# A graph network's first attention layer: target rows added by the gathering DMA, masks written first

## The chip, the core and the metric

The kernel runs on one core of a Trainium2 chip. Its engines work side by side, each through its own queue of instructions, and wait for each other on semaphores: TensorE (PE; its weight loads are PEld), VectorE (DVE), ScalarE (ACT), GpSimd (POOL) and SyncE (SP), which issues plain DMAs. GpSimd issues the indirect ones, which gather table rows by index. The metric is the device time of one execution in microseconds (us), as the median of several runs.

## The reference

There are 3125 nodes with 256 features and 50000 edges, sorted by target. A gated convolution and a normalisation come first. Then two attention layers (4 heads of 128, then 1 head of 256) follow, each with a loop edge on every node. This is the part that the change touches:

```python
def _gatv2_conv(x, src, dst, eattr, Wl, Wr, We, att, bias, concat):
    xl = (x @ Wl).reshape(N, H, C)
    xr = (x @ Wr).reshape(N, H, C)
    e = (eattr @ We).reshape(-1, H, C)
    m = xl[src] + xr[dst] + e
    score = jnp.sum(jax.nn.leaky_relu(m, NEG_SLOPE) * att, -1)
    smax = jax.ops.segment_max(score, dst, num_segments=N)
    ex = jnp.exp(score - smax[dst])
    denom = jax.ops.segment_sum(ex, dst, num_segments=N)
    alpha = ex / (denom[dst] + 1e-16)
    out = jax.ops.segment_sum(alpha[:, :, None] * xl[src], dst, num_segments=N)
    out = out.reshape(N, H * C) if concat else out.mean(axis=1)
    return out + bias
```

## The kernel before, in words

Nodes are cut into 26 tiles of 128 (`NT`), edges into 416 steps (`STEPS`) of up to 128 edges whose targets all lie in one tile. A table made at the start (`setup`) holds for each step and edge the source and target row (`k["idx"]`), the target's place in its tile (`k["dl"]`), and for each step its tile's number (`k["tile_i"]`). The stages follow each other with a barrier between: `setup`; `gated_steps` (416 steps of the gated convolution); `gated_nodes`; `project` (layer 1: both products of all nodes, written to the tables `d_xl1` and `d_xr1` in HBM); `attention_steps` (layer 1, 416 steps); `attended_nodes` (division, bias, statistics); `project` and `attention_steps` for layer 2; `last_nodes`.

`attention_steps` is a pipeline in program order: at step i each engine does what is due of steps i to i-5, and waits on semaphores. For step i, GpSimd gathers 128 source rows of 2 KB (`xl`) and, in layer 1, 128 target rows (`xr`) into rings of 8 slots; both reads of indices go through a copy of four steps' indices (`ix`; `dl` likewise), made by GpSimd every fourth step. TensorE turns both into the messages `m_ps`, four quarters (`K`) of 128 columns each: source rows transposed, target rows transposed on top (L1204), the edge part added (L1210). ScalarE makes a scaled copy (`slope`, L1239) and VectorE the leaky maximum (`leaky`, L1309). Two steps later TensorE multiplies it with the attention vector, broadcast over all 128 outputs (L1185, fp32, two passes in the trace for each of four heads), and adds -1e30 for all other targets, a matmul of `cold` with the scaled identity `bigi` (L1187). VectorE takes the maximum (L1291), makes the next `cold`, and finds the new lowest value and by how much to fade the older sums (`low`, `fade`, L1303 and L1306). ScalarE keeps `low` (L1243), makes the exponentials of each head (L1247) and copies their transposes (L1253), which TensorE turns (L1228) and then multiplies with the source rows still in `xl` (L1220). VectorE adds the result to the running sums `k["acc"]`, faded (L1282). In TensorE's queue a step reads: scores and masks of step i-2, messages of step i, sum of step i-4, turns of step i-3.

VectorE and ScalarE need a step's tile number in a register. The helper `Numbers` (L121 to L126) loads eight of them every eighth step. In layer 2 there is one head of two quarters, and target rows come from tiles kept in SBUF by matmul (L1209) instead of a gather; its code is the same function.

`attended_nodes` takes each of the 26 tiles through four products with the reciprocal of `k["den"]` plus bias (L838) and its statistics (L844), all on VectorE. In `project`, ScalarE copies the left product from PSUM to `k["acc"]` (L962), whence SyncE writes it to `d_xl1`; VectorE adds the edge mean to the right one (`xre`), and GpSimd adds both (L994) for the score of the loop edge.

## Time and profile before

| | us |
|---|---|
| median of 3 runs | 4170.2 (4169.53 to 4171.05) |
| profiled execution | 4168.47 |
| its span, first to last instruction | 4166.7 |
| mean granted clock of TensorE | 0.958 of full |
| TensorE busy | 3667.4 (88%) |
| VectorE busy | 3154.4 (76%) |
| ScalarE busy | 2040.7 (49%) |
| GpSimd busy | 1914.7 (46%) |
| packets of the software queue (q0) | 32.3% of 16 DMA engines' span |

Busy times are sums over the whole span; stages differ, so what counts for a change is the stage it lies in. Starts are given in us from the first instruction. A row of the timeline may merge several instructions of one kind (its count stands at the end); matmuls are pipelined and their ends modelled, so the distance between starts tells more than a duration. A granted clock of 1.00 is TensorE's upper level, 2.4 GHz, and 0.50 the lower.

### The profile page before, as it was taken

Reading aid. Unit: us, or ns where it says so; the run is one execution under the profiler, and the core shown is the slowest. Engines: PE = TensorE matmul, PEld = TensorE weight load, DVE = VectorE, ACT = ScalarE, POOL = GpSimd, SP = SyncE. Lnnn points to the kernel's source line nnn. Section 1 sums busy time; section 2 is a strip of 40 time slices with the busy share of each in tenths; the row PEclk is TensorE's granted clock in tenths of the full one; section 3 lists DMA queues with packets and bytes.
Section 4 is the critical chain, followed back from the end, with each engine's and each line's share of the span. In section 5 each row is a group of like instructions: output and inputs, shape, how many; then the busy total and the mean of one; then the engine's idle time right before and its main releaser. Section 6 shows DMA issues by size and latency. Waiting matters only on the chain. (4 is left out here: it accounts for less than half of the span.)

```text
span 4166.7 us, 98438 instructions
## 1 busy us (share of the span) xinstructions
PE 3667.4 (88%) x27944; PEld 3104.6 (75%) x27944; DVE 3154.4 (76%) x10860; ACT 2040.7 (49%) x8592; POOL 1914.7 (46%) x2525
## 2 busy tenths in 40 slices
PE   5599999999958799999999999999746998999990
PEld 1366666666633699999999999999635888888880
DVE  4566666666677677777777777777776888888887
ACT  0133333333313566666666666666523555555550
POOL 0544444444433555555555555555246555555543
PEclk9799999999979999999999999999878999999995
DMA  5544444444422444444444454444300333333331
GB/s 192 141 124 116 124 116 123 117 122 118 121 52 110 140 139 141 140 140 140 140 141 140 141 141 140 140 140 140 79 18 30 105 105 105 104 107 104 106 95 35
DMA packets 242723, 486.49 MB, mean 117 GB/s; under 512 B 72622, under 2 KB 122634, under 8 KB 242224
## 3 DMA queue, kind: packets, MB, share of 16 engines
q0 software_dynamic: 120384, 383.36, 32.3%
q1 hardware_dynamic: 111110, 83.98, 6.9%
q10 hardware_dynamic: 10730, 13.14, 0.9%
q8 instruction: 234, 3.83, 0.4%
q14 instruction: 265, 2.17, 0.2%
HBM read 448.28 MB, written 32.04 MB: 115 GB/s over the span
## 5 line engine op out<-in xcount | busy, mean ns | idle before, releaser
L1170 POOL DMA_INDIRECT t_xl<-d_xl,t_ix x832 | 791.2, 951 | 1031.8 <-PE banks L1220 869.7
L1185 PE MATMUL banks<-t_leaky,att_col 128*128 128x128 f32 x4992 | 830.6, 289 | 0.0
L1220 PE MATMUL banks<-t_xl,t_exps_t 128*128 128x128 f32 (+1 forms) x4160 | 739.7, 309 | 94.8 <-ACT t_exps_t L1253 94.6
L1185 PEld LDWEIGHTS banks<-t_leaky,att_col 128*128 128x128 f32 x4992 | 722.2, 191 | 45.0
L1247 ACT ACTIVATE t_exps<-banks,t_low 128x128 f32<-128x128 f32 x2080 | 729.8, 366 | 0.2
L1239 ACT ACTIVATE t_slope<-banks 128x512 f32<-128x512 f32 (+1 forms) x832 | 410.0, 493 | 647.5 <-PE banks L1210 642.2
L1204 PE MATMUL banks<-ident,t_xl 128*128 128x128 f32 x2496 | 697.4, 279 | 28.9 <-DMA t_xr<-d_xr,t_ix 15.8
L1282 DVE SCALAR_TENSOR_TENSOR acc<-acc,t_fade,banks 128x128 f32 (+1 forms) x2080 | 662.0, 368 | 1.0 <-issue 0.3
L1309 DVE TENSOR_TENSOR t_leaky<-banks,t_slope 128x512 f32<-128x512 f32 (+1 forms) x832 | 463.1, 557 | 250.8 <-ACT t_slope L1239 249.5
L1220 PEld LDWEIGHTS banks<-t_xl,t_exps_t 128*128 128x128 f32 x4160 | 529.5, 192 | 122.7 <-ACT t_exps_t L1253 117.9
L682 DVE TENSOR_TENSOR g_z<-banks,g_xw 128x512 f32<-128x512 f32 x416 | 287.7, 692 | 348.5 <-PE banks L632 348.3
L1210 PE MATMUL banks<-t_ea,we 128*128 128x128 bf16 x2496 | 548.5, 220 | 0.0
L621 POOL DMA_INDIRECT g_xw<-d_xw,g_ix x416 | 396.2, 952 | 189.9 <-issue 95.6
L665 ACT ACTIVATE g_rt<-banks 128x256 f32<-128x256 f32 x416 | 159.4, 383 | 647.0 <-PE banks L641 647.0
L1170 POOL DMA_INDIRECT t_xr<-d_xr,t_ix x416 | 393.2, 945 | 139.6 <-issue 139.6
L1187 PE MATMUL banks<-bigi,t_cold 128*128 128x128 bf16 x2080 | 456.2, 219 | 0.0
L1291 DVE TENSOR_REDUCE t_top<-banks 128x4 f32<-128x512 f32 (+1 forms) x832 | 405.3, 487 | 65.2 <-PE banks L1187 64.6
L1204 PE MATMUL banks<-ident,t_xr 128*128 128x128 f32 x1664 | 454.7, 273 | 0.0
L632 PE MATMUL banks<-wee,g_eat 128*128 128x512 f32 x832 | 427.0, 595 | 28.0 <-DMA g_eat<-in_ea64t 28.0
L1247 ACT ACTIVATION_READ_ACCUMULATOR t_exps<-banks,t_low 128x1 f32 x2080 | 431.4, 207 | 0.0
L648 PE MATMUL banks<-w,g_rt 128*128 128x256 f32 x1664 | 428.2, 380 | 0.0
L1204 PEld LDWEIGHTS banks<-ident,t_xl 128*128 128x128 f32 x2496 | 351.3, 141 | 55.1 <-issue 16.9
(191 smaller groups left out, 6716.8 us busy)
## 6 DMA issues: line engine op xcount, KB each, us to landing
t_dlb<-d_dl SPq DMA_DIRECT2D x104, 256.0 KB
g_eat<-in_ea64t SPq DMA_DIRECT2D x416, 32.0 KB, 2.2
t_xl<-d_xl,t_ix POOLq DMA_INDIRECT x832, 3.3
t_ea<-d_ea SPq DMA_DIRECT2D x208, 36.0 KB
d_xw<-s_xws SPq DMA_DIRECT2D x26, 256.0 KB
g_xw<-d_xw,g_ix POOLq DMA_INDIRECT x416
d_xl<-acc SPq DMA_DIRECT2D x26, 256.0 KB
d_xr<-p_xr SPq DMA_DIRECT2D x26, 256.0 KB
```

The source lines that it names most:

```text
L632: nc.tensor.matmul(edge_ps[:, i.slot(2)], eat[:, i.slot(RING)], k["wee"][:], start=True, stop=True).then_inc(edge_made, 1)
L648: nc.tensor.matmul(o, rt[:, j.slot(2), c * P:(c + 1) * P], k["w2"][:, c], start=(c == 0), stop=False)
L1170: nc.gpsimd.indirect_dma_start(out=rows[:, i.slot(RING)], out_offset=None, in_=k[f"d_x{side}{layer}"], in_offset=at).then_inc(landed[i.slo ...
L1185: nc.tensor.matmul(o, w["att_col"][:, c:c + 1].to_broadcast((P, P)), leaky[:, j.slot(4), c * P:(c + 1) * P], start=(c == h * ch // P), sto ...
L1187: last = nc.tensor.matmul(o, cold[:, j.slot(4)], k["bigi"][:], start=False, stop=True, skip_group_check=True)
L1204: nc.tensor.matmul(o, rows[:, i.slot(RING), cols], k["ident"][:], is_transpose=True, start=(r == 0), stop=False, skip_group_check=True)
L1210: last = nc.tensor.matmul(o, w["we"][:, cols], ea[:, i.k // IRING % 2, i.k % IRING], start=False, stop=True, skip_group_check=True)
L1220: last = nc.tensor.matmul(sum_ps[:, j.slot(2), cols], exps_t[:, j.slot(2), h * P:(h + 1) * P], xl[:, j.slot(RING), cols], start=True, stop ...
L1239: nc.scalar.activation(slope[:, i.slot(2)], m_ps[:, i.slot(2), 0:W], ACT.Copy, scale=SLOPE).then_inc(slope_made, 1)
L1247: last = nc.scalar.activation(exps[:, j.slot(2), cols], wide_ps[:, j.slot(2), cols], ACT.Exp, bias=low[:, j.slot(2), h:h + 1], accum_out=s ...
L1282: last = nc.vector.scalar_tensor_tensor(row, row, fade[:, j.slot(4), h:h + 1], sum_ps[:, j.slot(2), cols], ALU.mult, ALU.add)
L1309: nc.vector.tensor_tensor(leaky[:, i.slot(4)], m_ps[:, i.slot(2), 0:W], slope[:, i.slot(2)], ALU.max).then_inc(leaky_made, 1)
```

## The change

In the first attention layer the target rows are no longer gathered to a ring of their own: a second indirect DMA, issued four steps behind (`ADD`), adds them onto the source rows in `xl`, which has 16 slots now. TensorE transposes the sum once. The weighted sum thus also runs over the target's own row; so the running sums begin with both products of the loop edge (`project`), and `attended_nodes` takes the target's row off again, times den / (den + 1e-16), with new work on SyncE (26 loads of rows), ScalarE (four scalings a tile) and GpSimd (one subtraction a tile). In both layers the masks go ahead of the scores: one matmul of `cold` with a `bigi` that repeats for all heads, and then the scores on top. In all three loops of steps the indices and places are read straight from their tables, without GpSimd's copies.

The diff, cut to its core (allocations of tiles and semaphores and the unchanged ends of hunks are left out):

```diff
 def setup
                 nc.gpsimd.affine_select(out=k["bigi"][:], in_=k["bigi"][:], compare_op=ALU.not_equal, fill=BIG,
-                                        base=0, pattern=[[-1, P]], channel_multiplier=1).then_inc(consts, 1)
+                                        base=0, pattern=[[0, HEADS], [-1, P]], channel_multiplier=1).then_inc(consts, 1)
...
 def gated_steps
-                    half = i.k // IRING % 2
-                    if i.k % IRING == 0:
-                        if i.back(2 * IRING).live:
-                            pool.wait_ge(msg_made, i.back(IRING + 1).done)
-                        nc.gpsimd.tensor_copy(dl[:, half], k["dl"][:, bass.ds(i.s, IRING)])
-                        nc.gpsimd.tensor_copy(ix[:, half], k["idx"][:, bass.ds(i.s, IRING), :]).then_inc(ix_ready, 1)
-                        pool.wait_ge(ix_ready, i.turns(IRING))
-                        nc.gpsimd.nop(nofuse=True)
...
-                    at = bass.IndirectOffsetOnAxis(ap=ix[:, half, i.k % IRING, 0:1], axis=0)
+                    at = bass.IndirectOffsetOnAxis(ap=k["idx"][:, i.s, 0:1], axis=0)
...
 def attended_nodes
                 sp.dma_start(bias[:], a["cb1"].to_broadcast((P, W))).then_inc(loaded, 16)
+                for t in range(NT):
+                    if t >= 4:
+                        sp.wait_ge(scaled, t - 3)
+                    sp.dma_start(xr[:, t % 4], k["d_xr1"][t * P:(t + 1) * P, :]).then_inc(xr_in[t % 4], 16)
...
+                act.wait_ge(shares, 1)
+                for t in range(NT):
+                    act.wait_ge(xr_in[t % 4], 16 * (t // 4 + 1))
+                    if t >= 2:
+                        act.wait_ge(divided, t - 1)
+                    for h in range(HEADS):
+                        cols = slice(h * HID, (h + 1) * HID)
+                        last = nc.scalar.activation(off[:, t % 2, cols], xr[:, t % 4, cols], ACT.Identity,
+                                                    scale=k["den"][:, t, h:h + 1])
+                    last.then_inc(scaled, 1)
...
+                pool.wait_ge(loaded, 16)
+                for t in range(NT):
+                    pool.wait_ge(scaled, t + 1)
+                    nc.gpsimd.tensor_tensor(off[:, t % 2], bias[:], off[:, t % 2], ALU.subtract).then_inc(based, 1)
...
+                for t in range(NT + 1):
+                    if t < NT:
+                        dve.wait_ge(based, t + 1)
                         for h in range(HEADS):
+                            last = nc.vector.scalar_tensor_tensor(k["acc"][:, t, cols], k["acc"][:, t, cols],
+                                                                  whole[:, t * HEADS + h:t * HEADS + h + 1],
+                                                                  off[:, t % 2, cols], ALU.mult, ALU.add)
                         last.then_inc(divided, 1)
...
 def project (layer 1)
-                        nc.scalar.copy(tile_of(k["acc"], j.s, W), xl_ps[:, j.slot(2), 0:W]).then_inc(l_taken, 1)
+                            nc.scalar.copy(xls[:, j.slot(2)], xl_ps[:, j.slot(2), 0:W]).then_inc(l_taken, 1)
...
-                        nc.vector.tensor_tensor(xre[:, j.slot(2)], xr[:, j.slot(2)], w["ebias"][:], ALU.add).then_inc(xre_made, 1)
+                            nc.vector.tensor_tensor(tile_of(k["acc"], j.s, W), xl_ps[:, j.slot(2), 0:W], xr[:, j.slot(2)],
+                                                    ALU.add).then_inc(xre_made, 1)
...
 def attention_steps
-    RING = 8
+    RING = 16 if layer == 1 else 8
+    ADD = 4
...
-                        for c, side in enumerate("lr"[:3 - layer]):
-                            at = bass.IndirectOffsetOnAxis(ap=ix[:, half, i.k % IRING, c:c + 1], axis=0)
-                            rows, landed = (xl, xl_in) if side == "l" else (xr, xr_in)
-                            nc.gpsimd.indirect_dma_start(out=rows[:, i.slot(RING)], out_offset=None, in_=k[f"d_x{side}{layer}"],
-                                                         in_offset=at).then_inc(landed[i.slot(RING)], 16)
-                every_step(body, U, STEPS, 0)
+                        at = bass.IndirectOffsetOnAxis(ap=k["idx"][:, i.s, 0:1], axis=0)
+                        nc.gpsimd.indirect_dma_start(out=xl[:, i.slot(RING)], out_offset=None, in_=k[f"d_xl{layer}"],
+                                                     in_offset=at).then_inc(xl_in[i.slot(RING)], 16)
+                    j = i.back(ADD)
+                    if layer == 1 and j.live:
+                        pool.wait_ge(xl_in[j.slot(RING)], j.turns(RING) * 16)
+                        nc.gpsimd.nop(nofuse=True)
+                        at = bass.IndirectOffsetOnAxis(ap=k["idx"][:, j.s, 1:2], axis=0)
+                        nc.gpsimd.indirect_dma_start(out=xl[:, j.slot(RING)], out_offset=None, in_=k["d_xr1"],
+                                                     in_offset=at, compute_op=ALU.add).then_inc(xr_in[j.slot(RING)], 16)
+                every_step(body, U, STEPS, ADD if layer == 1 else 0)
...
                         pe.wait_ge(leaky_made, j.done)
+                        nc.tensor.matmul(wide_ps[:, j.slot(2), 0:HP], cold[:, j.slot(4)],
+                                         k["bigi"][:, 0:heads].rearrange("p h e -> p (h e)"), start=True, stop=False, skip_group_check=True)
                         for h in range(heads):
                             o = wide_ps[:, j.slot(2), h * P:(h + 1) * P]
                             for c in range(h * ch // P, (h + 1) * ch // P):
-                                nc.tensor.matmul(o, w["att_col"][:, c:c + 1].to_broadcast((P, P)), leaky[:, j.slot(4), c * P:(c + 1) * P],
-                                                 start=(c == h * ch // P), stop=False, skip_group_check=True)
-                            last = nc.tensor.matmul(o, cold[:, j.slot(4)], k["bigi"][:], start=False, stop=True,
-                                                    skip_group_check=True)
+                                last = nc.tensor.matmul(o, w["att_col"][:, c:c + 1].to_broadcast((P, P)), leaky[:, j.slot(4), c * P:(c + 1) * P],
+                                                        start=False, stop=(c == (h + 1) * ch // P - 1), skip_group_check=True)
...
-                            pe.wait_ge(xl_in[i.slot(RING)], i.turns(RING) * 16)
                             pe.wait_ge(xr_in[i.slot(RING)], i.turns(RING) * 16)
...
-                            gathered = (xl,) if layer == 2 else (xl, xr)
-                            for r, rows in enumerate(gathered):
-                                nc.tensor.matmul(o, rows[:, i.slot(RING), cols], k["ident"][:], is_transpose=True,
-                                                 start=(r == 0), stop=False, skip_group_check=True)
+                            nc.tensor.matmul(o, xl[:, i.slot(RING), cols], k["ident"][:], is_transpose=True,
+                                             start=True, stop=False, skip_group_check=True)
```

How the queues stand before and after, in three places. TensorE, one step in the middle of the first layer's loop, from the weighted sum on (`t_xl`, `t_xr` are the rings, `t_ea` the edge part, `t_cold` the mask, `att_col` the attention vector); before:

```order
L1220 MATMUL banks<-t_xl,t_exps_t 128x128 x4
L1228 MATMUL banks<-ident,t_exps 128x128 x4
L1185 MATMUL banks<-t_leaky,att_col 128x128
L1187 MATMUL banks<-bigi,t_cold 128x128
L1185 MATMUL banks<-t_leaky,att_col 128x128
L1187 MATMUL banks<-bigi,t_cold 128x128
L1185 MATMUL banks<-t_leaky,att_col 128x128
L1187 MATMUL banks<-bigi,t_cold 128x128
L1185 MATMUL banks<-t_leaky,att_col 128x128
L1187 MATMUL banks<-bigi,t_cold 128x128
L1204 MATMUL banks<-ident,t_xl 128x128
L1204 MATMUL banks<-ident,t_xr 128x128
```

and after the change:

```order
L1246 MATMUL banks<-t_xl,t_exps_t 128x128 x4
L1254 MATMUL banks<-ident,t_exps 128x128 x4
L1211 MATMUL banks<-bigi,t_cold 128x512
L1216 MATMUL banks<-t_leaky,att_col 128x128 x4
L1230 MATMUL banks<-ident,t_xl 128x128
L1236 MATMUL banks<-t_ea,we 128x128
L1230 MATMUL banks<-ident,t_xl 128x128
L1236 MATMUL banks<-t_ea,we 128x128
L1230 MATMUL banks<-ident,t_xl 128x128
```

Behind the turns of the shares stood score, mask, score, mask for four heads; now one mask of 512 columns and four scores stand there, and of three matmuls in each quarter of the messages two are left.

GpSimd at the start of the first layer's loop (`t_ix` and `t_dl` are the copies of indices and places); before:

```order
L1152 MEMSET t_ea 128x1024
L1160 COPY t_dl<-dl 128x4
L1161 COPY t_ix<-idx 128x8
L1170 DMA t_xl<-d_xl,t_ix 128x512
L1170 DMA t_xr<-d_xr,t_ix 128x512
L1170 DMA t_xl<-d_xl,t_ix 128x512
```

and after:

```order
L1184 MEMSET t_ea 128x1024
L1192 DMA t_xl<-d_xl,idx 128x512 x5
L1199 DMA t_xl<-d_xr,idx 128x512
L1192 DMA t_xl<-d_xl,idx 128x512
L1199 DMA t_xl<-d_xr,idx 128x512
```

The two copies are gone, five source gathers come ahead of the first target gather, and this writes to the same ring as they do.

TensorE in the second layer, from the weighted sum of one step to the first transpose of the next messages; before:

```order
L1220 MATMUL banks<-t_xl,t_exps_t 128x256
L1228 MATMUL banks<-ident,t_exps 128x128
L1185 MATMUL banks<-t_leaky,att_col 128x128 x2
L1187 MATMUL banks<-bigi,t_cold 128x128
L1204 MATMUL banks<-ident,t_xl 128x128
```

and after:

```order
L1246 MATMUL banks<-t_xl,t_exps_t 128x256
L1254 MATMUL banks<-ident,t_exps 128x128
L1211 MATMUL banks<-bigi,t_cold 128x128
L1216 MATMUL banks<-t_leaky,att_col 128x128 x2
L1230 MATMUL banks<-ident,t_xl 128x128
```

The mask, which stood behind the two scores, stands ahead of them; nothing else moved there.

## Rows read from the trace of the kernel before

**Rows 1.** Windows: us; busy us of PE, PEld, DVE, ACT, POOL; clock; DMA.

```profile
1386.04:2981.91 1595.87, 1574.18 (x14886) 1524.94 (x14887) 1256.08 (x4538) 1098.78 (x4958) 815.10 (x1032) 1.00 0.49 140
3230.97:4059.54 828.57, 754.20 (x7455) 685.22 (x7454) 738.59 (x3307) 478.65 (x2480) 423.06 (x616) 1.00 0.36 104
2999.98:3042.82 42.84, 0.00 (x0) 0.00 (x0) 42.80 (x131) 0.00 (x0) 0.00 (x0) 0.50 0.00 0
```

**Rows 2.** Timeline of TensorE, first layer: start, us, engine, line, operation, count.

```profile
1904.43 0.39 PE L1185 MATMUL banks<-t_leaky,att_col 128*128 128x128 f32 x2
1904.66 0.22 PE L1187 MATMUL banks<-bigi,t_cold 128*128 128x128 bf16 x1
1904.71 0.44 PE L1185 MATMUL banks<-t_leaky,att_col 128*128 128x128 f32 x2
...
1905.65 0.22 PE L1187 MATMUL banks<-bigi,t_cold 128*128 128x128 bf16 x1
1905.71 0.28 PE L1204 MATMUL banks<-ident,t_xl 128*128 128x128 f32 x1
1905.83 0.27 PE L1204 MATMUL banks<-ident,t_xr 128*128 128x128 f32 x1
1905.93 0.22 PE L1210 MATMUL banks<-t_ea,we 128*128 128x128 bf16 x1
1905.99 0.28 PE L1204 MATMUL banks<-ident,t_xl 128*128 128x128 f32 x1
...
1906.83 1.11 PE L1220 MATMUL banks<-t_xl,t_exps_t 128*128 128x128 f32 x8
...
1908.21 0.39 PE L1185 MATMUL banks<-t_leaky,att_col 128*128 128x128 f32 x2
```

**Rows 3.** Timeline of VectorE and ScalarE in the same step.

```profile
1906.95 0.16 DVE L1306 TENSOR_TENSOR t_fade<-t_low,low 128x4 f32<-128x4 f32 x1
1907.03 0.60 ACT L1239 ACTIVATE t_slope<-banks 128x512 f32<-128x512 f32 x1 [1.13 <-PE banks L1210]
...
1907.52 0.18 ACT L1243 COPY low<-t_low 128x4 f32 x1
...
1909.08 0.60 ACT L1253 COPY t_exps_t<-banks 128x512 f32<-128x512 f32 x1
```

**Rows 4.** Timeline of ScalarE and TensorE in an eighth step.

```profile
1637.55 0.60 ACT L1239 ACTIVATE t_slope<-banks 128x512 f32<-128x512 f32 x1 [1.13 <-PE banks L1210]
...
1639.41 0.19 ACT L1243 COPY low<-t_low 128x4 f32 x1 [1.26 <-DVE t_fade L1306]
...
1640.98 0.59 ACT L1253 COPY t_exps_t<-banks 128x512 f32<-128x512 f32 x1
...
1641.63 0.38 PE L1220 MATMUL banks<-t_xl,t_exps_t 128*128 128x128 f32 x1 [0.33 <-ACT t_exps_t L1253]
```

**Rows 5.** Timeline at the layer's end, where ScalarE is idle.

```profile
2985.61 0.16 DVE L1306 TENSOR_TENSOR t_fade<-t_low,low 128x4 f32<-128x4 f32 x1
...
2985.90 0.19 ACT L1243 COPY low<-t_low 128x4 f32 x1 [1.33 <-DVE t_fade L1306]
```

**Rows 6.** DMA, 1400 to 2960 us: queue, packets, MB, share; us to landing.

```profile
q0 software_dynamic: 64766, 212.28, 46.8%
...
t_xr<-d_xr,t_ix POOLq DMA_INDIRECT x405, 3.6
```

**Rows 7.** DMA of 100 to 130 us, the gathers of the setup.

```profile
q0 software_dynamic: 576, 1.57, 36.0%
```

**Rows 8.** Groups by line, 1400 to 2960 us: busy, mean ns, idle before.

```profile
L1170 POOL DMA_INDIRECT t_xl<-d_xl,t_ix x405 | 385.2, 951 | 623.2 <-PE banks L1220 613.4 <-issue 8.1 <-POOL t_ix L1161 1.7
L1170 POOL DMA_INDIRECT t_xr<-d_xr,t_ix x405 | 382.8, 945 | 136.3 <-issue 136.3
```

**Rows 9.** Groups by line and shape, whole span: ScalarE and GpSimd.

```profile
L1247 ACT ACTIVATE t_exps<-banks,t_low 128x128 f32<-128x128 f32 x2080 | 729.8, 366 | 0.2
...
L994 POOL TENSOR_TENSOR p_own_m<-acc,p_xre 128x512 f32<-128x512 f32 x26 | 39.7, 1527 | 92.9 <-DVE p_xre L1052 92.9
```

More of the change, by code:

```diff
@@ L167, in gnn @@
         k["ident"] = sb("ident", [P, P])
-        k["bigi"] = sb("bigi", [P, P], BF16)
+        k["bigi"] = sb("bigi", [P, HEADS, P], BF16)
         k["node_row"] = sb("node_row", [P, P])
@@ L692, in body @@
                     if j.live:
[L693 to L695 removed]
+                        nc.vector.tensor_scalar(hot[:, j.slot(2)], k["node_row"][:], k["dl"][:, j.s:j.s + 1],
                                                 None, ALU.is_equal)
@@ L810, in attended_nodes @@
         bias = sb("an_bias", [P, W], F32, own)
+        xr = sb("an_xr", [P, 4, W], F32, own)
+        off = sb("an_off", [P, 2, W], F32, own)
         loaded = sem("an_loaded", own)
@@ L815, in attended_nodes @@
         rooted = sem("an_rooted", own)
+        xr_in = [sem(f"an_xr_in{i}", own) for i in range(4)]
+        shares = sem("an_shares", own)
+        scaled = sem("an_scaled", own)
+        based = sem("an_based", own)
         divided = sem("an_divided", own)
@@ L863, in project @@
         xr = sb(n + "xr", [P, 2, W], F32, own)
-        xre = sb(n + "xre", [P, 2, W], F32, own)
+        if layer == 1:
+            xls = sb(n + "xls", [P, 2, W], F32, own)
+        else:
+            xre = sb(n + "xre", [P, 2, W], F32, own)
         own_m = sb(n + "own_m", [P, 2, W], F32, own)
@@ L896, in project @@
         m_set = sem(n + "m_set", own)
-        l_out = sem(n + "l_out", own)
+        if layer == 1:
+            l_out = [sem(n + f"l_out{i}", own) for i in range(2)]
+        else:
+            l_out = sem(n + "l_out", own)
         r_out = [sem(n + f"r_out{i}", own) for i in range(2)]
@@ L912, in body @@
                     nc.sync.nop(nofuse=True)
-                    sp.dma_start(k[f"d_xl{layer}"][bass.ds(i.s * P, P), :], tile_of(k["acc"], i.s, W)).then_inc(l_out, 16)
-                    if layer == 1:
+                    if layer == 2:
+                        sp.dma_start(k["d_xl2"][bass.ds(i.s * P, P), :], tile_of(k["acc"], i.s, W)).then_inc(l_out, 16)
+                    else:
+                        sp.dma_start(k["d_xl1"][bass.ds(i.s * P, P), :], xls[:, i.slot(2)]).then_inc(l_out[i.slot(2)], 16)
                         sp.wait_ge(r_taken, i.done)
@@ L918, in _ @@
                 run_steps(sp, body, 2, NT, 0)
-                sp.wait_ge(l_out, 16 * NT)
-                if layer == 1:
+                if layer == 2:
+                    sp.wait_ge(l_out, 16 * NT)
+                else:
                     for i in range(2):
+                        sp.wait_ge(l_out[i], 16 * (NT // 2))
                         sp.wait_ge(r_out[i], 16 * (NT // 2))
@@ L937, in body @@
                             pe.wait_ge(r_taken, j.back(2).done)
+                            if layer == 1:
+                                pe.wait_ge(xre_made, j.back(2).done)
                         for bank, m in ((xl_ps, w["wl"]), (xr_ps, w["wr"])):
@@ L961, in body @@
                         act.wait_ge(rows_made, j.done)
-                        nc.scalar.copy(tile_of(k["acc"], j.s, W), xl_ps[:, j.slot(2), 0:W]).then_inc(l_taken, 1)
+                        if layer == 1:
+                            if j.back(2).live:
+                                act.wait_ge(l_out[j.slot(2)], j.back(2).turns(2) * 16)
+                            nc.scalar.copy(xls[:, j.slot(2)], xl_ps[:, j.slot(2), 0:W]).then_inc(l_taken, 1)
+                        else:
+                            nc.scalar.copy(tile_of(k["acc"], j.s, W), xl_ps[:, j.slot(2), 0:W]).then_inc(l_taken, 1)
                         if j.back(2).live:
@@ L993, in body @@
                             pool.wait_ge(leaked, j.back(2).done)
-                        nc.gpsimd.tensor_tensor(own_m[:, j.slot(2)], tile_of(k["acc"], j.s, W), xre[:, j.slot(2)],
+                        nc.gpsimd.tensor_tensor(own_m[:, j.slot(2)], tile_of(k["acc"], j.s, W),
+                                                w["ebias"][:] if layer == 1 else xre[:, j.slot(2)],
                                                 ALU.add).then_inc(summed, 1)
@@ L1084, in attention_steps @@
     with ExitStack() as own:
-        ix = sb(n + "ix", [P, 2, IRING, 2], I32, own)
-        dl = sb(n + "dl", [P, 2, IRING], F32, own)
         xl = sb(n + "xl", [P, RING, W], F32, own)
-        if layer == 1:
-            xr = sb(n + "xr", [P, RING, W], F32, own)
-        else:
+        if layer == 2:
             dlb = sb(n + "dlb", [P, 2, IRING, P], F32, own)
@@ L1107, in attention_steps @@
         sum_ps = ps(n + "sum_ps", [P, 2, 512], own)
-        ix_ready = sem(n + "ix_ready", own)
         xl_in = [sem(n + f"xl_in{i}", own) for i in range(RING)]
```

44 lines of the change are left out of this document (14 added, 30 removed).

## The prediction

> **What bounds the kernel now.** I read the busy time by stage first. In the first attention layer, from its first slope to its last, TensorE works in 1574.2 of 1595.9 us at a granted clock of 1.00, while VectorE has 1256, ScalarE 1099 and GpSimd 815 [rows 1]. These 415 periods take 3.845 us each. Then the timeline of TensorE for one step: it starts at 1904.43 and the next at 1908.21, so an undisturbed step is 3.78 us with no gap in it [rows 2]. TensorE is the bound, and what leaves its queue there comes off the step. In the second layer it is busy in 754 of 828.6 us [rows 1], so it is the main bound there too. The addition of nodes after the first layer is VectorE's alone: 42.84 us for 26 tiles, 1.65 each.
>
> The missing 0.065 us (3.845 against 3.78) comes from every eighth step, when VectorE and ScalarE load the next eight tile numbers into registers, one after the other. ScalarE's copy of `low` starts 1.86 us after its slope instead of 0.49, and TensorE's weighted sum is held up [rows 3, 4]. This term grows below.
>
> **The change, part by part.**
>
> *Four transposes less (first layer).* A quarter of the messages takes 0.28 us: source rows 0.12, target rows 0.10 to 0.11, edge part 0.06 [rows 2]. Without the target rows it is about 0.17 to 0.18: 4 x 0.11 less, 0.43 us.
>
> *Masks first and in one piece (first layer).* Now each of four heads has two passes of scores and a mask: 1.28 us from 1904.43 to 1905.71. The first head takes 0.28; the three whose first pass follows a mask take 0.33 (1904.71 on), so a score pass right behind a short bf16 matmul stands 0.05 us longer [rows 2]. The change leaves one mask matmul of 512 columns, priced at four of 0.055, 0.22 us: the long one leaves time for the weights behind it. Three times 0.055 goes: 0.17 us. So TensorE's step is 3.78 - 0.43 - 0.17 = 3.18 us, scores and masks 1.11 and messages 0.69 of it.
>
> *What is late next: ScalarE's chain.* From the start of the last mask to VectorE's `fade` are 1.30 us (1905.65 to 1906.95); from `fade` to ScalarE's copy of `low` 0.29 where nothing else holds it [rows 5]; from there to the copy of the turned shares 1.56 (1907.52 to 1909.08) [rows 3]; from that to TensorE's sum 0.65 (1640.98 to 1641.63) [rows 4]. After the change the last pass of the scores starts 1.00 into the step and, being fp32, I let it end 0.05 later; the sum could start at 1.00 + 0.05 + 1.30 + 0.29 + 1.56 + 0.65 = 4.85. TensorE reaches the next step's sum at 3.18 + 1.11 + 0.69 = 4.98. So an undisturbed step still runs at 3.18, with 0.13 us to spare. In the eighth step, ScalarE is late by 1.86 - 0.49 = 1.37 plus the 0.28 that it has in hand now (1907.52 against 1906.95 + 0.29): 1.65 in all. Of this 0.5 reaches TensorE today; then 1.65 - 0.13, 1.52, would, or 0.19 a step. The mean step is 3.18 + 0.19 = 3.37 us, and 415 x (3.845 - 3.37) = **197 us** fall away. Ends: the loss stays at 0.065 a step (3.245, 249 us), or each load costs another microsecond (3.50, 143 us).
>
> *The addition in the DMA.* Today one gather of 256 KB occupies the 16 DMA engines for 0.90 us: 46.8% of 3.845 is 1.80 for two [rows 6]. No row shows a gather that adds. Below, it is as dear as a plain one, 0.90. Above, it moves its bytes twice, the old ones read back and the sum written, each at the slowest rate of a gather in this trace (576 packets with 1.57 MB in 36% of 30 us, 110 us of one engine a MB against 55 for these [rows 6, 7]): 3.6. I take twice the plain gather, 1.8, since these rows move the same bytes of the same tables. Then the DMA engines need 2.7 us a step, under 3.37, and it costs nothing. The Trainium skill (Collectives: The Full Stack, The bandwidth ceiling) states that a DMA that adds is held back by its two source reads, and gives half the rate; by this an addition takes 1.8 us and the sum above stands. No row shows it yet.
>
> *GpSimd.* A step needs two gathers of 0.95 with 0.34 between: 2.57 us [rows 8]. The new wait for the source rows is for a gather four steps old, which lands 3.6 us after its issue [rows 6], and behind it in the queue stands only the next gather. With 16 slots the addition is issued 8 steps ahead of the transposes, some 27 us. Covered, as long as the instruction that adds isn't over 0.8 us longer than 0.95. The copies of indices that go lie in GpSimd's idle time of 1.5 us a step (613.4 over 405) [rows 8]: nothing. At the start of the layer the first addition stands behind five source gathers instead of one: 4 x 1.28, **+5 us**.
>
> *Nodes after the first layer.* ScalarE's four scalings (0.37 each by its exponentials) and GpSimd's subtraction (1.53 by its additions of 128x512) [rows 9] now stand ahead of VectorE's first tile: +3. With two buffers a tile takes half the way round, (1.5 + 1.5 + 1.0 + 0.4) / 2 = 2.2 us, the 1.0 being VectorE's four products out of its 1.65 and the 0.4 an allowance for hand-overs; or it stays at VectorE's 1.65 where these overlap better: 0 to 14. **+10** in all. The 26 loads of target rows run ahead and are hidden. The projection ahead of layer 1 swaps one VectorE addition for another of the same shape and copies to a staging tile: 0.
>
> *Second layer.* One short mask now stands ahead of two heads' worth of passes: the first pass then follows a bf16 matmul, +0.055 in each of 416 steps, 23 us; but TensorE idles 74 us there and some of it takes this up: 0 to 23, **+15**.
>
> Sum: -197 + 5 + 10 + 15 = -167 us. The profiled execution took 4168.5 us, 1.7 under the median of 4170.2; 4168.5 - 167 + 1.7 = **4003 us** as a median. A measurement of this kernel tells about 0.2%, 8 us, from no change.
>
> **The rivals.**
>
> *A. The addition is the bound, and the kernel is slower.* Place: the software queue of the 16 DMA engines in the first layer. If an addition takes A, the step is 0.90 + A once this passes 3.37, so A = 2.47 starts to cost; the 30 us of the other terms eat the rest at a step of 3.77, A = 2.87: from there the kernel is slower. At the upper bound of 3.6 the step is 4.5: 415 x 0.655 + 30 = +302, 4472 us. For it: the reading back of SBUF, adding and writing row by row of 2 KB is in no row. Against: the queue is 47% occupied now. I give it 0.23. Between 2.47 and 2.87, or with a GpSimd instruction about 1 us longer, the step is near 3.6: -102 + 30 = -72, 4098 us, 0.10.
>
> *B. The wide mask gains nothing.* If all loads of weights were hidden, four masks of 128 columns and one of 512 would cost the same. TensorE's step is then 3.35, ScalarE has 0.30 to spare, the eighth step loses 1.35, the mean is 3.52: -135, and the second layer loses nothing: -135 + 15 = -120, 4050 us. Against: the 0.28 and 0.33 of [rows 2]. 0.06. The Trainium skill (TensorE: Matmul & The Clock Gate, Architectural detail) says that the queue pulls weight loads ahead of matmuls in flight, which by itself leads here; by the 0.05 us of rows 2 the trace disagrees.
>
> *C. No change that can be told:* an addition close to 2.87, or gains and losses that cancel; 0.04.
>
> A fall of the granted clock is no case of its own: TensorE would fill 3.18 of 3.37, 94%, and the second layer has 1.00 with 91% [rows 1].
>
> **How the numbers follow.** Forecast 0.57, A 0.23, its milder form 0.10, B 0.06, C 0.04. The forecast's own ends are 4170.2 - 249 + 5 + 3 = 3929 and 4170.2 - 143 + 5 + 17 + 23 = 4072; since the low ends of all terms hardly come together, I begin its range at 3945. Faster: 0.57 + 0.10 + 0.06 = 0.73; same 0.04; slower 0.23. To leave out under 2 in 10, the range must go into A: up to 4270, a step of 4.02, an addition of 3.1 us.
>
> **What would show it.** Right: starts of the first pass of scores 3.18 us apart in ordinary steps and about 4.7 in every eighth; no target transposes; the mask as one row of about 0.2 us; TensorE's idle time ended by ScalarE's shares, not by a DMA; the DMA share in this layer near 0.8. Wrong: TensorE waits for the second gather, or GpSimd's second gather shows well over 0.95 us (A); wide scores still at 1.28 (B); a node stage (42.84 us now) beyond 60 us; the second layer's ordinary step unchanged.

## The result and the profile after

The changed kernel takes 4019.6 us (median of 4 runs, 4019.3 to 4020.3) against 4170.6 beside it: ratio 0.9637, 95% interval 0.9621 to 0.9654, 151 us less. The prediction was 167 us less, 4003. The profiled execution's span is 4017.4 us against 4166.7, so 149.3 us are to be found in it. From the first slope of a layer to its last, and the node stage from its first product to just behind its last statistics, the windows read (us; busy us of PE, PEld, DVE, ACT, POOL; granted clock; DMA share; GB/s):

```profile
1391.71:2798.69 1406.98, 1327.49 (x11984) 1277.55 (x11985) 1253.42 (x4536) 1134.96 (x4958) 1043.69 (x823) 1.00 0.79 158
2821.76:2887.10 65.34, 0.00 (x0) 0.00 (x0) 58.06 (x133) 31.83 (x97) 32.11 (x25) 0.50 0.31 88
3074.43:3913.77 839.34, 772.06 (x7455) 704.57 (x7454) 745.78 (x3307) 478.60 (x2480) 388.19 (x411) 1.00 0.36 103
```

Set against [rows 1], with the starts and ends of these windows:

| stretch | before | after | difference | forecast |
|---|---|---|---|---|
| up to the first slope of layer 1 | 1386.04 | 1391.71 | +5.7 | +5 |
| layer 1, 415 periods | 1595.87 | 1406.98 | -188.9 | -197 |
| last slope of layer 1 to first of layer 2 | 249.06 | 275.74 | +26.7 | +10 |
| layer 2, 415 periods | 828.57 | 839.34 | +10.8 | +15 |
| from there to the end | 107.16 | 103.63 | -3.5 | 0 |

The large term and the small ones came near their forecasts; the stage between the layers did not. Four views show it. First TensorE in one step of layer 1, to be set beside [rows 2] (start, us, engine, line, operation, count):

```profile
1899.41 0.38 PE L1211 MATMUL banks<-bigi,t_cold 128*128 128x512 bf16 x1
1899.63 1.05 PE L1216 MATMUL banks<-t_leaky,att_col 128*128 128x128 f32 x8
1900.52 0.27 PE L1230 MATMUL banks<-ident,t_xl 128*128 128x128 f32 x1
1900.63 0.22 PE L1236 MATMUL banks<-t_ea,we 128*128 128x128 bf16 x1
1900.68 0.28 PE L1230 MATMUL banks<-ident,t_xl 128*128 128x128 f32 x1
...
1901.20 1.11 PE L1246 MATMUL banks<-t_xl,t_exps_t 128*128 128x128 f32 x8
1902.15 0.60 PE L1254 MATMUL banks<-ident,t_exps 128*128 128x128 f32 x4
1902.58 0.38 PE L1211 MATMUL banks<-bigi,t_cold 128*128 128x512 bf16 x1
```

The step is 3.17 us (1899.41 to 1902.58) instead of 3.78. Mask and eight passes take 1.11 (forecast 1.11), the mask 0.22 of it up to the first pass; the four quarters of messages 0.68 (forecast 0.69).

Second, the step in which tile numbers are loaded, in the timelines of VectorE, ScalarE and TensorE (in brackets the idle time before and what ended it):

```profile
1752.00 0.60 ACT L1265 ACTIVATE t_slope<-banks 128x512 f32<-128x512 f32 x1 [0.36 <-PE banks L1236]
...
1753.04 0.16 DVE L1327 SCALAR_TENSOR_TENSOR t_low<-t_top,low 128x4 f32<-128x4 f32 x1 [0.83 <-issue]
...
1753.23 0.16 DVE L1330 TENSOR_TENSOR t_fade<-t_low,low 128x4 f32<-128x4 f32 x1
...
1754.30 0.19 ACT L1269 COPY low<-t_low 128x4 f32 x1 [1.71 <-DVE t_fade L1330]
...
1755.88 0.59 ACT L1279 COPY t_exps_t<-banks 128x512 f32<-128x512 f32 x1
...
1756.34 0.62 ACT L1265 ACTIVATE t_slope<-banks 128x512 f32<-128x512 f32 x1
...
1756.52 1.16 PE L1246 MATMUL banks<-t_xl,t_exps_t 128*128 128x128 f32 x8 [1.39 <-ACT t_exps_t L1279]
...
1759.94 0.60 ACT L1265 ACTIVATE t_slope<-banks 128x512 f32<-128x512 f32 x1 [0.91 <-PE banks L1236]
```

VectorE stands 0.83 us before `low` with nothing to wait for (its load), then ScalarE a microsecond behind `fade` (1753.23 to 1754.30, its own load), and TensorE 1.39 us before its sum. This period is 4.34 and the next 3.60: 1.17 + 0.43 = 1.60 us lost in eight steps, 1.52 forecast. The whole layer loses 1406.98 - 415 x 3.17 = 91 us, 0.22 a step, where 0.19 was forecast; 52 x 1.60 are 83, and longer periods here and there, which the forecast did not price, make up the other 8.

Third, GpSimd and the DMA from 1420 to 2700 us: groups by line (busy us, mean ns, idle before), then queue with packets, MB and share, then median us to landing. [Rows 6, 8] have the same of before.

```profile
L1199 POOL DMA_INDIRECT t_xl<-d_xr,idx x382 | 590.9, 1547 | 118.4 <-issue 116.3 <-DMA t_xl<-d_xl,idx 2.1
L1192 POOL DMA_INDIRECT t_xl<-d_xl,idx x382 | 377.1, 987 | 194.3 <-issue 113.3 <-PE banks L1246 80.7 <-DMA t_xl<-d_xl,idx 0.3
```

```profile
q0 software_dynamic: 85515, 200.22, 78.1%
...
t_xl<-d_xr,idx POOLq DMA_INDIRECT x382, 5.3
t_xl<-d_xl,idx POOLq DMA_INDIRECT x382, 4.3
```

The instruction that gathers with addition costs GpSimd 1.55 us, not 0.95. With the other and two gaps of 0.30 a step needs 0.99 + 1.55 + 0.60 = 3.14 of the 3.35 us that a step takes here (1280 / 382), and only 0.21 (80.7 / 382) is left in which it waits for a slot. That is a mean: the waits lie mostly in the eighth steps (1.94 us at 1758.46), and in an ordinary step GpSimd's 3.14 stands just 0.03 under TensorE's 3.17. TensorE, for its part, is not held up by it: of the groups by line in that stretch, the transposes (L1230) have no idle time before them and the sums (L1246) all of it, ended by ScalarE.

```profile
L1246 PE MATMUL banks<-t_xl,t_exps_t 128*128 128x128 f32 x3016 | 422.4, 283 | 69.5 <-ACT t_exps_t L1279 69.2
...
L1230 PE MATMUL banks<-ident,t_xl 128*128 128x128 f32 x1511 | 297.0, 277 | 0.0
```

Fourth, the node stage: two tiles in the timeline of its engines, then VectorE's shares and the first start on ScalarE, then all products of VectorE (ns min/median/max).

```profile
2831.55 2.23 DVE L853 SCALAR_TENSOR_TENSOR acc<-acc,rden,an_off 128x128 f32<-128x128 f32 x4 [0.56 <-POOL an_off L838]
...
2831.84 1.26 POOL L838 TENSOR_TENSOR an_off<-an_bias,an_off 128x512 f32<-128x512 f32 x1 [0.32 <-ACT an_off L828]
2833.70 0.68 DVE L859 BATCH_NORM_STATS2 st<-acc 128x6 f32<-128x512 f32 x1
2833.87 1.28 ACT L828 ACTIVATE an_off<-an_xr,den 128x128 f32<-128x128 f32 x4 [2.11 <-DVE acc L853]
2834.30 1.12 DVE L853 SCALAR_TENSOR_TENSOR acc<-acc,rden,an_off 128x128 f32<-128x128 f32 x4
2835.22 1.32 POOL L838 TENSOR_TENSOR an_off<-an_bias,an_off 128x512 f32<-128x512 f32 x1 [2.12 <-ACT an_off L828]
2835.34 0.68 DVE L859 BATCH_NORM_STATS2 st<-acc 128x6 f32<-128x512 f32 x1
...
2836.58 1.70 DVE L853 SCALAR_TENSOR_TENSOR acc<-acc,rden,an_off 128x128 f32<-128x128 f32 x2 [0.55 <-POOL an_off L838]
```

```profile
2814.87 0.27 DVE L847 TENSOR_TENSOR den<-den,rden 128x104 f32<-128x104 f32 x1
...
2819.03 2.44 ACT L828 ACTIVATE an_off<-an_xr,den 128x128 f32<-128x128 f32 x8 [8.97 <-DMA an_xr<-d_xr]
```

```profile
L853 DVE SCALAR_TENSOR_TENSOR acc<-acc,rden,an_off x104: 326/339/1431, 2821.8 to 2885.3; 128x128 f32<-128x128 f32 x104
```

Two tiles take 5.03 us (2831.55 to 2836.58), 2.51 each; the forecast was 2.2 at most and before it was 1.65. The four products take 1.12 us in one tile and 2.23 in the next, and in that one a subtraction of GpSimd begins among them (2831.84) and ends at 2833.10. The other subtraction (2835.22) falls beside the statistics, which take 0.68 us as without it; VectorE then stands 0.55 us until that subtraction's result is there. The median product is 0.34 us, the longest 1.43.

### The profile page after: what moved, and what is told of

Its sections match the earlier page's. It is cut to its first block and busy times, and to the rows that moved or that the text cites. A ratio compares the mean times of both kernels' runs of the same rounds, so it can differ in the third digit from the quotient of the medians.

```text
span 4017.4 us, 91814 instructions
## 1 busy us (share of the span) xinstructions
PE 3438.6 (86%) x25032; PEld 2874.1 (72%) x25032; DVE 3177.0 (79%) x10861; ACT 2110.4 (53%) x8696; POOL 2110.6 (53%) x1927
## 5 line engine op out<-in xcount | busy, mean ns | idle before, releaser
L1192 POOL DMA_INDIRECT t_xl<-d_xl,idx x832 | 804.2, 967 | 657.5 <-PE banks L1246 506.7
L1246 PE MATMUL banks<-t_xl,t_exps_t 128*128 128x128 f32 (+1 forms) x4160 | 740.4, 309 | 143.9 <-ACT t_exps_t L1279 143.5
L610 POOL DMA_INDIRECT g_xw<-d_xw,idx x416 | 393.2, 945 | 635.1 <-DVE g_z L671 631.1
L1216 PE MATMUL banks<-t_leaky,att_col 128*128 128x128 f32 x4992 | 717.0, 280 | 0.0
L1199 POOL DMA_INDIRECT t_xl<-d_xr,idx x416 | 643.5, 1547 | 128.7 <-issue 125.7
L1216 PEld LDWEIGHTS banks<-t_leaky,att_col 128*128 128x128 f32 x4992 | 658.0, 191 | 20.4
L1246 PEld LDWEIGHTS banks<-t_xl,t_exps_t 128*128 128x128 f32 x4160 | 530.1, 192 | 174.3 <-ACT t_exps_t L1279 169.0
L1230 PE MATMUL banks<-ident,t_xl 128*128 128x128 f32 x2496 | 559.9, 278 | 34.6 <-DMA t_xl<-d_xr,idx 21.6
L1236 PE MATMUL banks<-t_ea,we 128*128 128x128 bf16 x2496 | 489.3, 220 | 0.0
L1273 ACT ACTIVATION_READ_ACCUMULATOR t_exps<-banks,t_low 128x1 f32 x2080 | 420.1, 202 | 0.0
L1230 PEld LDWEIGHTS banks<-ident,t_xl 128*128 128x128 f32 x2496 | 354.6, 142 | 52.0 <-DMA t_xl<-d_xr,idx 23.0
L1254 PE MATMUL banks<-ident,t_exps 128*128 128x128 f32 x2080 | 363.7, 273 | 3.1 <-ACT t_exps L1273 3.1
L1279 ACT COPY t_exps_t<-banks 128x512 f32<-128x512 f32 (+1 forms) x832 | 355.0, 427 | 7.5 <-PE banks L1254 3.6
```

Source lines behind the costliest of these rows:

```text
L1192: nc.gpsimd.indirect_dma_start(out=xl[:, i.slot(RING)], out_offset=None, in_=k[f"d_xl{layer}"], in_offset=at).then_inc(xl_in[i.slot(RING)] ...
L1199: nc.gpsimd.indirect_dma_start(out=xl[:, j.slot(RING)], out_offset=None, in_=k["d_xr1"], in_offset=at, compute_op=ALU.add).then_inc(xr_in[ ...
L1216: last = nc.tensor.matmul(o, w["att_col"][:, c:c + 1].to_broadcast((P, P)), leaky[:, j.slot(4), c * P:(c + 1) * P], start=False, stop=(c = ...
L1230: nc.tensor.matmul(o, xl[:, i.slot(RING), cols], k["ident"][:], is_transpose=True, start=True, stop=False, skip_group_check=True)
L1236: last = nc.tensor.matmul(o, w["we"][:, cols], ea[:, i.k // IRING % 2, i.k % IRING], start=False, stop=True, skip_group_check=True)
L1246: last = nc.tensor.matmul(sum_ps[:, j.slot(2), cols], exps_t[:, j.slot(2), h * P:(h + 1) * P], xl[:, j.slot(RING), cols], start=True, stop ...
```

## The experiments

All edits are to the changed kernel. Where a number of us follows a window, it runs from the first slope of the layer to the last. The kernel before had a median of 4175.3 us beside the runs with a plain gather alone, with either mask order and with early numbers in layer 1, and of 4170.1 beside the others; so ratios are compared, beside the changed kernel's 0.9637.

**Is the addition hidden?**

```diff
-                                                     in_offset=at, compute_op=ALU.add).then_inc(...)
+                                                     in_offset=at).then_inc(...)
```

> The second gather of the first layer copies the target rows over the source rows instead of adding them, so the source rows are left out of the scores and messages; everything else stands. Theory (TensorE and, in every eighth step, ScalarE's chain set the step of layer 1; the addition is hidden): 4020 us within 8, period of layer 1 still 3.39; GpSimd's second instruction falls from 1.55 to about 0.95 us and the share of the DMA engines in the layer from 0.79 to 2 x 0.90 / 3.39 = 0.53. Rival (the addition, in the DMA or by GpSimd's 3.1 us of 3.39 a step, slows the step): the period falls toward 3.2, that is 60 to 90 us less, 3930 to 3960.

Measured: 4015.9 us, ratio 0.9622 (0.9607 to 0.9636); layer 1 takes 1402.34 instead of 1406.98 us, 0.011 us a period. From 1420 to 2700 us:

```profile
L1199 POOL DMA_INDIRECT t_xl<-d_xr,idx x381 | 360.0, 945 | 127.9 <-issue 114.7 <-PE banks L1246 13.2
L1192 POOL DMA_INDIRECT t_xl<-d_xl,idx x380 | 358.9, 944 | 432.8 <-PE banks L1246 411.0 <-issue 21.8
```

```profile
q0 software_dynamic: 60938, 199.72, 53.4%
```

GpSimd's instruction falls by 0.60 us and its wait for slots grows from 0.21 to 1.08 us a step, the DMA share from 78.1 to 53.4%, and the time nearly stays. In the four traces that leave the code of this layer as it is in the changed kernel it takes 1406.98 to 1409.37 us, so the 4.6 to 7.0 us less are small but real: the addition is hidden but for these. Its price in the DMA queue follows: 0.534 x 1280 / 381 = 1.79 us of 16 engines for two plain gathers, 0.781 x 1280 / 382 = 2.62 with one that adds, so it takes 2.62 - 0.90 = 1.72 us, 1.9 times a plain one.

**Does the cover depend on the 16 slots?**

```diff
-    RING = 16 if layer == 1 else 8
-    ADD = 4
+    RING = 8
+    ADD = 2
```

> 8 slots instead of 16 in the first layer and the adding gather two steps behind the plain one instead of four, so that a plain gather is issued some 5 steps ahead of its use and the adding one 3 or so. Theory (16 slots and 4 steps have room to spare: a plain gather lands after 4.3 us, an adding one after 5.3, and the GpSimd queue needs 3.1 us a step): the step rises to that of a round through the slots. GpSimd waits until a slot is free, both gathers follow one another with their landing times: 4.3 + 5.3 + hand-overs over the 2 to 3 steps that are left, 3.6 to 4.6 us a step, 90 to 500 us more, 4110 to 4520. Rival (landing times are covered even so): 4020 within 15.

Measured, one execution: 4441.0 us; layer 1 takes 1832.38 us, 4.42 a period. TensorE's and GpSimd's groups from 1420 to 3100 us:

```profile
L1230 PE MATMUL banks<-ident,t_xl 128*128 128x128 f32 x1520 | 321.7, 292 | 361.8 <-DMA t_xl<-d_xr,idx 360.5
```

```profile
L1192 POOL DMA_INDIRECT t_xl<-d_xl,idx x381 | 376.6, 988 | 595.5 <-PE banks L1246 552.8 <-issue 42.7
```

Now the adding gather ends TensorE's idle time, 0.95 us a step, with the DMA queue at 58.4%: it is latency that is exposed, not the rate. The edit takes back the slots and half of the distance between the two gathers at once, so what each is worth is not told apart; the room that both give is what hides the addition.

**The wide mask.** The four masks of layer 1 stand behind their heads' scores again; the edit sets `first = layer != 1`:

```diff
+                        first = layer != 1
+                        if first:
                             nc.tensor.matmul(wide_ps[...], cold[...], k["bigi"][:, 0:heads]..., start=True, stop=False, ...)
...
+                            if not first:
+                                last = nc.tensor.matmul(o, cold[...], k["bigi"][:, 0], start=False, stop=True, ...)
```

> The first layer alone has its four masks behind the scores again, one for each head; the addition in the DMA stays. Theory (a score pass behind a short mask stands 0.05 us longer, three times a step): ordinary step 3.17 to 3.34, period 3.39 to between 3.50 and 3.55, 45 to 65 us more, 4065 to 4085. Rival (loads of weights are hidden, so that one wide mask and four short ones cost the same): 4020 within 8.

Measured: 4087.6 us, ratio 0.9789 (0.9774 to 0.9804), or 4082.6 on the scale of 4170.6; layer 1 takes 1477.46 us, 3.56 a period, 0.01 over the range given. TensorE in a step:

```profile
1800.13 0.39 PE L1219 MATMUL banks<-t_leaky,att_col 128*128 128x128 f32 x2
1800.35 0.22 PE L1222 MATMUL banks<-bigi,t_cold 128*128 128x128 bf16 x1
1800.41 0.44 PE L1219 MATMUL banks<-t_leaky,att_col 128*128 128x128 f32 x2
...
1801.40 0.28 PE L1236 MATMUL banks<-ident,t_xl 128*128 128x128 f32 x1
```

Scores and masks take 1.27 us (1800.13 to 1801.40) against 1.11, and the ordinary period is 3.34, 0.17 more: three times 0.055. The rival of hidden loads is out. The slower step gave ScalarE no relief in the eighth step, though: the loss there stayed (3.56 - 3.34 = 0.22 a step, as with the wide mask), which is why the time came out at the upper end.

**The second layer's order.** The same edit with `first = layer != 2`.

> The second layer alone has its mask behind the scores again. Theory (the first pass of scores, right behind a short bf16 matmul, stands 0.05 us longer on TensorE): the ordinary step goes from 1.824 back to 1.775 and the mean of 415 periods from 2.0225 to about 1.9965, 11 us less, up to 20: 4000 to 4009. Rival (the two orders cost the same and the 11 us come from something else in the changed layer): 4020 within 4.

Measured: 4015.4 us, ratio 0.9620 (0.9607 to 0.9633); by the intervals that is not told apart from the changed kernel, by the trace it is: layer 2 takes 830.54 instead of 839.34 us and its ordinary period is 1.775 again instead of 1.824. The other seven traces that keep the changed kernel's second layer have 836.3 to 838.1 us for it, so the order costs 6 to 9 us there, less than the 11 expected.

**The tile numbers.** In layer 1 VectorE and ScalarE load the next eight numbers at the end of the step before:

```diff
                         nc.scalar.copy(exps_t[:, j.slot(2)], turn_ps[:, 0:HP]).then_inc(copied, 1)
+                    if layer == 1 and 0 <= i.s - 1 < STEPS:
+                        tiles.of(i.s - 1)
                 every_step(body, U, STEPS, 3)
```

and the same behind VectorE's `leaky`.

> In the first layer VectorE and ScalarE load the next eight tile numbers at the end of the step before they need them, behind the work that others wait for. Theory (the loss of 1.6 us in every eighth step is ScalarE's chain, late by those loads): most of it goes, period 3.39 to between 3.18 and 3.25, 60 to 85 us less, 3935 to 3960, with GpSimd's 3.13 us a step the next bound. Rival (the eighth step is lost to something that comes round with it, such as GpSimd's queue or DMA arrivals): 4020 within 10.

Measured: 3957.3 us, ratio 0.9480 (0.9466 to 0.9495); layer 1 takes 1343.94 us, 3.238 a period. TensorE's idle time before its sums, from 1420 to 2700 us, falls from 69.5 to 14.9 us:

```profile
L1246 PE MATMUL banks<-t_xl,t_exps_t 128*128 128x128 f32 x3160 | 441.7, 283 | 14.9 <-ACT t_exps_t L1279 13.2
```

So most of what the eighth step lost was due to where the loads stood. Some 0.5 us are left there, nearly all in the second of the two periods, which still takes 3.60; the first falls from 4.34 to 3.22.

**Is that rest the addition's?** The two edits together (early numbers, plain second gather):

> The early tile numbers of the first layer together with a plain second gather (the source rows are again left out, as the target rows are copied over them). Theory (TensorE's 3.17 us sets the step even then, GpSimd's 3.13 stays just under it): within 8 us of the kernel with early numbers alone, 3950 to 3960. Rival (with the eighth step's loss gone, GpSimd's two gathers of 0.99 and 1.55 us or the addition are already a part of the 3.24 us that are left): the period falls from 3.24 to 3.17 to 3.20, 15 to 30 us less, 3925 to 3942.

Measured: 3945.8 us, ratio 0.9461 (0.9445 to 0.9477), between the two ranges; layer 1 takes 1336.99 us, 7 less than with the early numbers alone. The ordinary period is 3.169 in both. So of the 28 us that the layer still lies over 415 x 3.17, the addition and GpSimd's longer instruction hold about 7, no more, which fits the 5 to 7 above.

**The node stage: more buffers, or no subtraction.** First four buffers `an_off` instead of two (`t % 2` becomes `t % 4`, `t >= 2` becomes `t >= 4`).

> The node stage after the first layer has four buffers instead of two for the scaled target rows, so ScalarE may run four tiles ahead of VectorE. Theory (VectorE's products take twice their time while GpSimd subtracts, and VectorE and GpSimd are the bound together): per tile 2.5 us as now, or worse, since the two overlap even more; 4020 within 6. Rival (the round through two buffers sets 2.5 us a tile): falls to about 1.7 a tile, 15 to 20 us less, 4000 to 4005.

Then without GpSimd:

```diff
-            @block.gpsimd
-            def _(pool):
-                pool.wait_ge(loaded, 16)
-                for t in range(NT):
-                    pool.wait_ge(scaled, t + 1)
-                    nc.gpsimd.tensor_tensor(off[:, t % 2], bias[:], off[:, t % 2], ALU.subtract).then_inc(based, 1)
...
-                        dve.wait_ge(based, t + 1)
+                        dve.wait_ge(scaled, t + 1)
```

> GpSimd's subtraction in the node stage is left out (so the bias is, and the scaled target rows are added with the wrong sign); VectorE waits for ScalarE's scaling instead. Theory (GpSimd's work slows VectorE's): four products take 1.0 to 1.1 us in every tile instead of up to 2.23, 1.65 us a tile, the stage 22 us shorter and 3 less ahead of its first tile: 3990 to 4000. Rival (VectorE's products are as slow without GpSimd, because of their own operands): 2.2 us or more a tile, under 10 us less: 4010 to 4020.

Measured: with four buffers 4016.5 us, ratio 0.9627 (0.9611 to 0.9643), and 275.2 us between the layers, as with two (275.7). Without the subtraction 3996.7 us, ratio 0.9579 (0.9563 to 0.9595), and 253.6 us between them, 22.1 less. VectorE's products, first with four buffers, then without the subtraction:

```profile
L853 DVE SCALAR_TENSOR_TENSOR acc<-acc,rden,an_off 128x128 f32<-128x128 f32 x104 | 48.7, 526 | 6.4 <-POOL an_off L838 6.4
```

```profile
L846 DVE SCALAR_TENSOR_TENSOR acc<-acc,rden,an_off x104: 329/343/353, 2821.8 to 2863.2; 128x128 f32<-128x128 f32 x104
```

More buffers turn most of VectorE's waiting into longer products (0.526 us mean instead of 0.473) and shorten the stage itself by only 2.6 us, from 65.1 to 62.5; without GpSimd no product is longer than 0.353. The round through the buffers is not the bound: a product of VectorE and that subtraction of GpSimd don't run at once.

**Toward a faster kernel.** Early numbers in both layers and the second layer's mask behind its scores:

> In both layers VectorE and ScalarE load the next eight tile numbers a step early, and the second layer has its mask behind the scores. Theory: the 66 us of the first layer and the 9 of the second layer's order add, and in the second layer the early loads take off a part of what every eighth step loses there, (3.00 + 2.18 - 2 x 1.775) / 8 = 0.20 us a step, of which TensorE's own load of the same numbers stays: 10 to 50 us more off, 3895 to 3940. Rival (in the second layer it is TensorE's own load alone that costs): no gain there beyond the order, 3940 to 3955.

Measured: 3887.3 us, ratio 0.9319 (0.9303 to 0.9334), below the range expected. Layer 1 takes 1342.45 us, layer 2 771.01, 1.858 a period: the early loads took 59.5 us off the 830.54 that the order alone gives. TensorE's own load costs less there than was thought, as 1.858 against an ordinary 1.775 leaves 0.66 us in eight steps for all that remains.

Then the node stage without GpSimd as well: ScalarE scales the identity by the negated shares into `diag`, TensorE sums bias and scaled rows in PSUM, and VectorE's products read that.

```diff
+                    nc.tensor.matmul(off_ps[:, t % 2], k["ident"][:], bias[:], start=True, stop=False, ...)
...
+                    for h in range(HEADS):
+                        cols = slice(h * HID, (h + 1) * HID)
+                        last = nc.tensor.matmul(off_ps[:, t % 2, cols], diag[:, t % 2, cols], xr[:, t % 4, cols], start=False, stop=True, ...)
+                    last.then_inc(based, 1)
```

> Early tile numbers in both layers, the second layer's mask behind the scores, and a node stage without GpSimd: ScalarE scales the identity by the negated shares, TensorE adds bias and scaled target rows in PSUM, VectorE's four products read that bank. Theory (GpSimd's subtraction is what slows VectorE): products at 1.1 us or less in every tile, a tile 1.65 us instead of 2.47, the stage 20 us shorter, 3860 to 3870 against 3887. Rival (reading PSUM, or TensorE after a long idle time, sets a new bound): 1.9 us or more a tile, less than 15 us: 3872 to 3890.

Measured: 3871.9 us, ratio 0.9282 (0.9266 to 0.9297), 15 us under the last one and the fastest of all, between the two ranges. The node stage's window (without the last statistics, 0.7 us more), and in it VectorE's products and TensorE:

```profile
2758.93:2805.33 46.40, 44.72 (x250) 32.02 (x249) 44.17 (x129) 31.94 (x97) 0.00 (x0) 0.98 0.43 125
```

```profile
L861 DVE SCALAR_TENSOR_TENSOR acc<-acc,rden,banks x104: 339/342/349, 2758.9 to 2804.5; 128x128 f32<-128x128 f32 x104
```

```profile
2791.23 1.02 PE L839 MATMUL banks<-an_bias,ident 128*128 128x512 f32 x2
2792.09 1.05 PE L844 MATMUL banks<-an_xr,an_diag 128*128 128x128 f32 x8
2792.98 1.02 PE L839 MATMUL banks<-an_bias,ident 128*128 128x512 f32 x2
```

No product is longer than 0.349 us, as the theory has it; but a tile takes 1.75 (2791.23 to 2792.98), since TensorE now fills it, 0.86 for the bias and 0.89 for the rows.

## Why the prediction came out as it did

**TensorE's step (3.18 forecast, 3.17).** Right in both parts. The messages fell to 0.68 us, and the wide mask is worth 0.17, as putting it back alone shows. The Trainium skill (TensorE: Matmul & The Clock Gate, Architectural detail) says that the queue can pull weight loads ahead of matmuls in flight. The trace agrees that the load for a head's scores begins early, together with the mask ahead of it (1800.35 in the run with four masks). That it is then hidden, as rival B had it, doesn't follow: behind a mask of 0.055 us the scores stand 0.055 longer, behind one of 0.22 they don't. That the load is the reason is argued from these two lengths, not shown by itself. What the transposes are worth was likewise read from the trace alone, as no run puts them back.

**The eighth step (1.52 us lost, 1.60; mean 3.37, 3.39).** The mechanism was right: moving the loads a step ahead takes 63 us off layer 1. Of the 8 us between -197 and -189, 4 are this term, slightly too small, and 4 come back from the ordinary step (3.17, not 3.18), so what is left is the 8 us of longer periods. About half of these go with the plain gather, so the addition's cost, put at nothing, has a part in them.

**The addition in the DMA (1.8 us, 1.72).** Right in size, though it was picked from between 0.9 and 3.6 with no row for it, and hidden but for the 5 to 7 us that the plain gather saves in the layer. The Trainium skill (Collectives: The Full Stack, The bandwidth ceiling) gives an adding transfer half the rate for its two source reads; by the ratio of 1.9 the trace agrees, while the bytes on record stay at 200 MB, so the second read itself is not seen. Rival A is out: the price is under the 2.47 at which it would have begun.

**GpSimd.** The forecast listed an instruction well over 0.95 us as a sign of A. It took 1.55, 0.60 longer, inside the 0.8 allowed; the cover held with 0.21 us a step to spare on the mean and 0.03 in an ordinary step. This was nearer than the text had it.

**Nodes after the first layer (+10, +26.7).** This is the step that failed, by size and by reason; the forecast itself named a stage beyond 60 us as a sign that it was wrong, and it took 65.1. Two parts. The stage's first product comes 23.1 us after the layer's last slope instead of 18.1, +5.0 where +3 was put down. The forecast had the loads of target rows run ahead and hidden, but ScalarE, whose shares are ready at 2815.14, waits for the first rows until 2819.03. And a tile takes 2.5 us, not 1.65 to 2.2. The forecast counted a round through two buffers in which products and subtraction overlap freely. They don't: the run without the subtraction takes back 22.1 us, that with four buffers 2.6 in the stage. The Trainium skill (SBUF — State Buffer, SBUF: two separate sides) says that VectorE with two operands in SBUF and a GpSimd operation that reads SBUF take a shared port in turn, each for a whole instruction. The trace agrees: one product in such a tile takes 1.43 us, between the 1.26 of the subtraction beside it and the 1.60 of both together, while the median stays at 0.34. The forecast did without this rule; with it, a subtraction's time would have come on top of VectorE's own wherever a product meets one.

**Second layer (+15, +10.8).** Right in kind: 0.049 us in an ordinary step, of which the layer's idle time takes up a part. Undoing it alone gives 6 to 9 us back.

**Start of layer 1 (+5, +5.7).** Near the forecast partly by luck. From GpSimd's memset, which opens the layer, to the first slope it takes 14.16 us instead of 10.47, that is 3.7 more; the first addition goes out 7.4 us after the memset, the first gather of target rows went out 3.4 after it. With the addition two steps behind (the run with 8 slots) the first slope comes after 11.8, which bears the reason out. The other 2.0 us are there when the layer opens, where the traces of the changed kernel and its edits differ by up to 3 among themselves. The 3.5 us of the tail were not forecast and stay unexplained.

So the forecast held because its one large term was worked out from an undisturbed step and its follower, the late ScalarE; of the 18 us by which its sum missed the span, the stage between the layers makes 17. That the smaller misses cancel (8 in layer 1, -4 in the second layer, -3.5 at the end) is luck.

## What to carry to other kernels

When the bound engine gets faster, work out what its partner's periodic delays will then cost: here the loads of tile numbers rose from 0.065 to 0.22 us a step, and moving them a step ahead was worth more than any other edit tried (63 us in layer 1, 59 in layer 2). An addition moved into a gather is nearly free while ring and queue have room (5 to 7 us of 1407 here), so price its DMA time, its issuing instruction and its landing, and give it slots enough to land. A step handed to GpSimd beside VectorE is only hidden if VectorE's instructions beside it are not held up: here the products, which read two operands from SBUF, were, and the statistics, which read one, were not. The longest duration of VectorE's instructions tells, not their mean.

## What the hardware showed that was not expected

- The gather that adds occupies GpSimd for 1.55 us instead of 0.95, and the plain one beside it takes 0.99; the plain one's landing rises from 3.4 to 4.3 us, the adding one lands after 5.3.
- A plain gather of 128 rows makes 80 packets (60938 over 761); with addition 144 ((85515 - 382 x 80) / 382).
- With 8 slots, and the addition two steps behind, the same two gathers cost 1.0 us a step at a DMA share of 58%: a queue that is far from full can still set the pace.
